# State attention of the third layer: an unrolled schedule over eight head pairs in place of a loop over four quads

## What was changed

The function is rewritten. The loop over quads becomes straight code over eight pairs, run as ten steps; a step p issues the attention of pair p, the q, k and slot projections of pair p + 1, and the norm, transposes and output product of pair p - 1, interleaved. v and g of one pair (256 + 256 columns) are made in four parts inside its own step. Besides:

- The slot scores take one product instead of three (high, low parts and bias are stacked on the partitions of one operand), the low-rank product moves into the same block.
- The weights for one pair, `pb`, are no longer a block matrix padded with zeros: each head's 64 slots sit on half of the partitions, and the `w2` and second `o` products use 64 rows at `tile_position=(64 * a_, 0)`.
- The softmax isn't divided by its row sum; the sum is squared and put into the eps of the output norm. The root is exp(-0.5 ln x).
- Rotary: the cosine product is written back into the bank, the sum reads the bank; v and g leave PSUM on ACT; the gate is one DVE operation per head and half, and POOL applies the norm factor.

Order of PE in a step, after:

```diff
-                slot_scores(0)
-                project(0, 0)
-                for p in range(2):
-                    for c in range(1, 4):
-                        project(p, c)
...
+            low_rank()
+            pe.wait_ge(zeroed, 1)
+            for p in range(-1, len(PAIRS) + 1):
+                turn_slots(p, 0)
+                turn_slots(p, 1)
+                turn_keys(p, 0, 0)
+                turn_keys(p, 0, 1)
+                scores(p, 0, 0)
+                scores(p, 0, 1)
+                slot_scores(p + 1)
+                values(p, 0)
+                turn_keys(p, 1, 0)
+                turn_keys(p, 1, 1)
+                scores(p, 1, 0)
+                scores(p, 1, 1)
+                values(p, 1)
+                key_states(p, 0)
+                key_states(p, 1)
+                turn_out(p - 1, 0, 0)
+                turn_out(p - 1, 0, 1)
+                values(p, 2)
+                slot_sums(p, 0)
+                turn_out(p - 1, 1, 0)
+                turn_out(p - 1, 1, 1)
+                slot_sums(p, 1)
+                values(p, 3)
+                value_states(p, 0)
+                value_states(p, 1)
+                out_product(p - 1, 0, 0)
+                turn_sums(p, 0)
+                out_product(p - 1, 0, 1)
+                turn_sums(p, 1)
+                out_product(p - 1, 1, 0)
+                out_product(p - 1, 1, 1)
+                project(p + 1, 0, 0)
+                turn_soft(p, 0)
+                project(p + 1, 0, 1)
+                turn_soft(p, 1)
+                project(p + 1, 1, 0)
+                weights(p, 0)
+                project(p + 1, 1, 1)
+                weights(p, 1)
+                project(p + 1, 2, 0)
+                outputs(p, 0)
+                project(p + 1, 2, 1)
+                outputs(p, 1)
+                project(p + 1, 3, 0)
+                project(p + 1, 3, 1)
```

Products that changed shape:

```diff
-                        key = ("w2", p, i)
-                        pe.wait_ge(pb_ready, g * 8 + (4 * p + 2 * (i // 2) + 2))
-                        pe.wait_ge(free[bank_of[key]], at(g, key))
-                        for t in (2 * i, 2 * i + 1):
-                            mm = pe.matmul(bank(key)[:, (t % 2) * 256:(t % 2 + 1) * 256], es[:, t * P:(t + 1) * P],
-                                           pb[:, t, :, :].rearrange("p a t -> p (a t)"), start=True, stop=True)
-                        mm.then_inc(full[bank_of[key]], 1)
-                    for i in range(4):
...
+            def slot_scores(p):
+                if p not in PAIRS:
+                    return
+                pe.wait_ge(slots_split, 2)
+                for h in range(NH):
+                    key = ("s", p, h)
+                    wait_emptied(pe, ("ls", -1, h))
+                    opens(pe, key)
+                    pe.matmul(bank(key)[:, :], slots_w[:, p * P:(p + 1) * P], low[:, half(h)], start=True,
+                              stop=True).then_inc(full[bank_of[key]], 1)
...
+            def weights(p, h):
+                if p not in PAIRS:
+                    return
+                keys = [("w2", p, h, a_) for a_ in range(2)]
+                wait_emptied(pe, ("tq", p, h))
+                opens(pe, keys[0])
+                opens(pe, keys[1])
+                for b in range(4):
+                    tok = slice((4 * h + b) * P, (4 * h + b + 1) * P)
+                    for a_ in range(2):
+                        r = slice(64 * a_, 64 * a_ + 64)
+                        mm = pe.matmul(bank(keys[a_])[:, b * P:(b + 1) * P], es[r, p % 2, tok], pb[r, tok],
+                                       start=True, stop=True, tile_position=(64 * a_, 0))
+                        if b == 3:
+                            mm.then_inc(full[bank_of[keys[a_]]], 1)
+
+            def outputs(p, h):
+                if p not in PAIRS:
+                    return
+                keys = [("o", p, h, a_) for a_ in range(2)]
+                pe.wait_ge(w2_ready, 4 * p + 2 * h + 2)
+                wait_emptied(pe, ("s2", p, h))
+                opens(pe, keys[0])
+                opens(pe, keys[1])
+                for b in range(4):
+                    t = 4 * h + b
+                    for a_ in range(2):
+                        out = bank(keys[a_])[:, b * P:(b + 1) * P]
+                        mm = pe.matmul(out, atw[:, t, a_, :], v[:, t, a_, :], start=True, stop=t == 0)
+                    for a_ in range(2 if t else 0):
+                        r = slice(64 * a_, 64 * a_ + 64)
+                        mm = pe.matmul(bank(keys[a_])[:, b * P:(b + 1) * P], pb[r, t * P:(t + 1) * P], s2[r, t, :],
+                                       start=False, stop=True, tile_position=(64 * a_, 0))
+                        if b == 3:
+                            mm.then_inc(full[bank_of[keys[a_]]], 1)
```

Order of DVE in a step, and the new forms of its operations:

```diff
+            def divide(p, h):
+                if p not in PAIRS:
+                    return
+                key = ("tq", p, h)
+                wait_full(dve, key)
+                dve.tensor_tensor(pb[:, half(h)], bank(key)[:, :], enz[:, p % 2, half(h)],
+                                  ALU.mult).then_inc(frees(key), 1)
...
+            def cosines(p, c, h):
+                if p not in PAIRS:
+                    return
+                k = 8 * p + 2 * c + h
+                key = ("q", p, c, h)
+                dve.wait_ge(swapped, 2 * k + 2)
+                dve.tensor_tensor(bank(key)[:, :], bank(key)[:, :], tab[:, 0, half(h)], ALU.mult).then_inc(times_cos, 1)
+
+            def rotate(p, c, h):
+                if p not in PAIRS:
+                    return
+                k = 8 * p + 2 * c + h
+                key = ("q", p, c, h)
+                dve.wait_ge(times_cos, k + 1)
+                dve.wait_ge(times_sin, k + 1)
+                dve.tensor_tensor(qt[:, c // 2, c % 2, half(h)], bank(key)[:, :], rope[:, k % 3, :],
+                                  ALU.add).then_inc(frees(key), 1)
+
+            def gate(p, h, a_):
+                if p not in PAIRS:
+                    return
+                key = ("o", p, h, a_)
+                dve.wait_ge(squared, 4 * p + 2 * h + a_ + 1)
+                wait_emptied(dve, ("vg", p, 2 * h + 1, 0))
+                dve.tensor_tensor(og[:, tiles(h), a_, :], bank(key)[:, :].rearrange("p (t d) -> p t d", d=DK),
+                                  g[:, p % 2, tiles(h), a_, :], ALU.mult).then_inc(frees(key), 1)
...
+            for p in range(-1, len(PAIRS) + 1):
+                clip(p + 1)
+                sum_slots(p + 1)
+                if p >= 0:
+                    invert(p + 1, 0)
+                add_states("s1", s1, s1_added, p, 0)
+                add_states("s1", s1, s1_added, p, 1)
+                if p >= 0:
+                    invert(p + 1, 1)
+                out_low(p - 1, 0, 0)
+                out_low(p - 1, 0, 1)
+                normalise(p, 0)
+                out_low(p - 1, 1, 0)
+                out_low(p - 1, 1, 1)
+                normalise(p, 1)
+                add_states("s2", s2, s2_added, p, 0)
+                add_states("s2", s2, s2_added, p, 1)
+                shift(p, 0)
+                shift(p, 1)
+                add_out(p - 1, 0, 0)
+                add_out(p - 1, 0, 1)
+                sum_rows(p, 0)
+                sum_rows(p, 1)
+                add_out(p - 1, 1, 0)
+                add_out(p - 1, 1, 1)
+                divide(p, 0)
+                cosines(p + 1, 0, 0)
+                divide(p, 1)
+                cosines(p + 1, 0, 1)
+                rotate(p + 1, 0, 0)
+                rotate(p + 1, 0, 1)
+                cosines(p + 1, 1, 0)
+                cosines(p + 1, 1, 1)
+                rotate(p + 1, 1, 0)
+                rotate(p + 1, 1, 1)
+                cosines(p + 1, 2, 0)
+                gate(p, 0, 0)
+                gate(p, 0, 1)
+                sum_squares(p, 0, 0)
+                sum_squares(p, 0, 1)
+                cosines(p + 1, 2, 1)
+                rotate(p + 1, 2, 0)
+                gate(p, 1, 0)
+                gate(p, 1, 1)
+                sum_squares(p, 1, 0)
+                sum_squares(p, 1, 1)
+                mean_squares(p)
+                rotate(p + 1, 2, 1)
+                cosines(p + 1, 3, 0)
+                cosines(p + 1, 3, 1)
+                rotate(p + 1, 3, 0)
+                rotate(p + 1, 3, 1)
+                if p < 0:
+                    invert(0, 0)
+                    invert(0, 1)
```

ACT, the root and its place in a step:

```diff
+            def root(p):
+                if p not in PAIRS:
+                    return
+                act.wait_ge(mean_sq, 2 * p + 2)
+                act.activation(norm_f[:, :, :], norm_f[:, :, :], ACT.Ln, scale=1.0 / DK).then_inc(rooted, 1)
+                act.wait_ge(rooted, 2 * p + 1)
+                act.activation(norm_f[:, :, :], norm_f[:, :, :], ACT.Exp, scale=-0.5).then_inc(rooted, 1)
...
+                copy_scores(p, 0, 0)
+                copy_scores(p, 0, 1)
+                exp_slots(p + 1)
+                root(p - 1)
+                copy_values(p, 0)
```

(280 more changed lines are left out.)

810 lines of the change are left out of this document (319 added, 491 removed), and 3 rows, old and new, of the table step_uses.

## What the kernel has to compute

```python
def _rope(x, cos, sin):
    x1, x2 = jnp.split(x, 2, axis=-1)
    return jnp.concatenate([x1 * cos - x2 * sin, x2 * cos + x1 * sin], axis=-1)
B, T, D = hidden_states.shape
hs = hidden_states
q = (hs @ Wq.T).reshape(B, T, H, DK)
k = (hs @ Wk.T).reshape(B, T, H, DK)
pos = jnp.arange(T, dtype=jnp.float32)
inv_freq = 1.0 / ROPE_BASE ** (jnp.arange(0, DK, 2, dtype=jnp.float32) / DK)
ang = pos[:, None] * inv_freq[None, :]
cos = jnp.cos(ang)[None, :, None, :]
sin = jnp.sin(ang)[None, :, None, :]
q = _rope(q, cos, sin).transpose(0, 2, 1, 3)
k = _rope(k, cos, sin).transpose(0, 2, 1, 3)
v = (hs @ Wv.T).reshape(B, T, H, DV).transpose(0, 2, 1, 3)
s = hs @ Ws1.T @ Ws2.T + bs2
s = jnp.clip(s, -CLAMP, CLAMP).reshape(B, T, H, M).transpose(0, 2, 1, 3)
z = jax.lax.cumlogsumexp(s, axis=2)
es = jnp.exp(s)
enz = jnp.exp(-z)
scale = DK ** (-0.5)
mask = jnp.tril(jnp.ones((T, T), dtype=bool))
A = jnp.einsum('bhtd,bhjd->bhtj', q, k) * scale
A = jnp.where(mask, A, 0.0)
ok = enz * jnp.einsum('bhtj,bhjm->bhtm', A, es)
qv = jax.nn.softmax(ok, axis=-1)
W2 = jnp.einsum('bhtm,bhjm->bhtj', qv * enz, es)
W2 = jnp.where(mask, W2, 0.0)
o = jnp.einsum('bhtj,bhjd->bhtd', W2, v)
o = o.transpose(0, 2, 1, 3)
g = (hs @ Wg.T).reshape(B, T, H, DV)
o_n = o * jax.lax.rsqrt(jnp.mean(o * o, axis=-1, keepdims=True) + EPS) * g_norm_weight
o_g = o_n * (g * jax.nn.sigmoid(g))
return o_g.reshape(B, T, H * DV) @ Wo.T
```

## Baseline

| what | value |
|---|---|
| median of 3 runs | 3119.86 us (3116.02 to 3133.87) |
| profiled execution | 3116.11 us, span 3114.4 us, mean granted clock 0.896 |
| PE busy over the span | 2630.8 us (84%) |
| DVE / ACT / POOL busy | 1718.6 / 1242.3 / 1259.5 us |

### Profiler output for the unedited kernel

One profiled execution on the slowest core, in us unless ns is written; L12 is line 12 of the kernel. 1 busy time (PEld: TensorE's weight loads), 2 busy tenths in 40 slices (PEclk: granted clock), 3 DMA queues, 4 the chain that ended last, 5 costly groups with the idle time before them and its releaser, 6 DMA issues. The chain is left out here.

```text
span 3114.4 us, 42163 instructions
## 1 busy us (share of the span) xinstructions
PE 2630.8 (84%) x14463; PEld 1771.3 (57%) x14466; DVE 1718.6 (55%) x2332; ACT 1242.3 (40%) x2083; POOL 1259.5 (40%) x1098
## 2 busy tenths in 40 slices
PE   5887899759999999997688686778787877998798
PEld 4444777534444444445544365666676666776576
DVE  3662455556666666633356232666757674554455
ACT  3464233534555555552245422434333332332222
POOL 3000344546888888883200042333242421442133
PEclk7798899878999999998768798989899987998799
DMA  1000111121011110100000011000010000110011
GB/s 45 1 2 7 49 46 35 49 79 33 22 35 35 35 31 18 28 1 27 15 1 1 9 47 45 14 14 22 1 35 0 29 0 22 46 46 24 22 37 43
DMA packets 40560, 81.95 MB, mean 26 GB/s; under 512 B 7904, under 2 KB 22112, under 8 KB 39776
## 3 DMA queue, kind: packets, MB, share of 16 engines
q1 hardware_dynamic: 37824, 76.32, 8.8%
q10 hardware_dynamic: 2592, 3.82, 0.3%
HBM read 60.19 MB, written 3.15 MB: 20 GB/s over the span
## 5 line engine op out<-in xcount | busy, mean ns | idle before, releaser
L1836 DVE TENSOR_REDUCE a1h_mseg<-bank 128x2 f32<-128x1024 f32 x256 | 302.3, 1221 | 188.1 <-PE bank L1601 179.7
L1763 ACT ACTIVATE a1h_prob<-bank 128x512 f32<-128x512 f32 x440 | 247.0, 598 | 192.9 <-PE bank L1657 105.7
L1585 POOL TENSOR_TENSOR a_qk<-a_qk,a1h_prob 128x512 f32<-128x512 f32 x230 | 298.7, 1330 | 52.0 <-ACT a1h_prob L1763 52.0
L63 POOL TENSOR_TENSOR f_wh<-f_raw,ones_r 128x768 fp32r<-128x768 f32 (+1 forms) x74 | 111.3, 1503 | 410.0 <-PE bank L402 373.0
L391 PE MATMUL bank<-x_norm_h,f_wh 128*128 128x512 f32 x592 | 242.7, 410 | 10.3 <-POOL f_wl L359 9.9
L391 PE MATMUL bank<-x_norm_l,f_wh 128*128 128x512 f32 x592 | 238.0, 402 | 0.0
L391 PE MATMUL bank<-x_norm_h,f_wl 128*128 128x512 f32 x592 | 237.4, 401 | 0.0
L600 DVE SCALAR_TENSOR_TENSOR f_tf<-bank,f_bias,f_sg 128x512 f32<-128x512 f32 x148 | 111.0, 750 | 203.3 <-PE bank L391 189.5
L1670 PE MATMUL bank<-a1h_prob,a_v 128*64 128x512 f32 x880 | 215.0, 603 | 0.0
L1655 PE MATMUL bank<-a1h_ql,a1h_k 128*128 128x512 f32 x512 | 203.0, 397 | 0.0
L488 ACT ACTIVATE f_hhi<-f_hf 128x512 fp32r<-128x512 f32 x124 | 78.3, 632 | 272.0 <-DVE f_hf L608 271.8
(11 more groups left out here) (571 smaller groups left out, 6394.8 us busy)
## 6 DMA issues: line engine op xcount, KB each, us to landing
f_raw<-in_l_w_dram SPq DMA_DIRECT2D x66, 385.0 KB, 3.1
a1h_st_q<-a_qk SPq DMA_DIRECT2D x128, 128.0 KB, 2.4
a_qk<-l_keys SPq DMA_DIRECT2D x32, 128.0 KB, 2.7
l2a_vraw<-in_l2a_wvg_dram SPq DMA_DIRECT2D x8, 512.0 KB, 3.8
l2a_qkraw<-in_l2a_wqk_dram SPq DMA_DIRECT2D x32, 128.0 KB, 2.1
f_raw<-in_l_w_dram SPq DMA_DIRECT2D x8, 449.0 KB, 3.4
a1p_raw<-in_l1a_w_dram SPq DMA_DIRECT2D x20, 128.0 KB, 2.0
l_keys<-a_qk SPq DMA_DIRECT2D x4, 512.0 KB, 4.0
```

The source lines that it names most:

```text
L63: return pool.tensor_tensor(dst, src, one.to_broadcast(list(src.shape)), ALU.mult)
L1585: pool.tensor_tensor(out, first, slot_of[t % NP], ALU.add).then_inc(sum_done, 1)
L1763: act.activation(slot_of[t % NP], core.bank[2 + t % 3][:, :], ACT.Exp, scale=scale).then_inc(p_ready, 1)
L1836: dve.tensor_reduce(mseg[:, :, qb, s], spare(("A", n, k))[:, :, :], AX.X, ALU.max).then_inc(a_read, 1)
```

## On the chip

Change in run time: -6.2%.

The changed kernel takes 2931.45 us in the median of 4 runs (2920.74 to 2936.94), the kernel before, in four runs, 3122.93 us (3116.02 to 3133.87): a ratio of 0.938 with a 95% interval of 0.9345 to 0.9416. The profiled execution took 2920.74 us, with a span of 2919.0 us and a mean granted clock of 0.911 (0.896 before).

What follows compares the result with a forecast made beforehand. PE was to become the limit: 60.5 us work plus 3 us waits made 63.5 us per pair, 21 less, times eight 168 us, minus 5 given back; clock gain and added waits about cancel. Predicted 2955 us, range 2900 to 3015.

Steps and rivals of the forecast that it cites:

- The main cause: In the pair loop, the next pair's projections and the last pair's output product fill PE's waits; faster by over 0.5% with 0.95.
- Waits of PE: PE's waits on one pair's own chain, softmax division and gated outputs, about 17 us per pair, with 3 us left.
- The clock: A granted clock above this stretch's 0.91 might add some 10 us of gain; table loads and crossing waits take about as much.
- Half rows: Weights and second output product, 46.4 and 43.3 us over eight pairs, about halve on half the rows: 5.6 us less per pair.
- PE's own work per pair: PE's work per pair falls from 67 us to about 60.5, by 5.6 from half rows and another 1 from slot scores.
- Filling and emptying: Filling the pipeline and the last pair's norm and output, with nothing beside them, give back perhaps 5 us.
- VectorE: DVE work per pair drops from 55 to an estimated 44 us: rotary sum reads a bank, division and v copies go.
- The strongest way to a slower kernel: Four in-order queues wait for each other at every interleaved step: a pair over 86 us, time 3135 us; slower with 0.03.

## Review

### Why the prediction was right, and where its terms were off

- **The main cause.** PE's program now puts another pair's projections and output product into the waits of a pair's own chain. With all the new operations but nothing interleaved the kernel took 3074.63 us, and interleaved 2931.45 us, so the order alone is worth 143 us of the 191 gained. The forecast (2955 us, 2900 to 3015, faster with 0.95) named this cause, and the measured time lies in its range, 24 us below its point.
- **Waits of PE, said to fall from 17 to 3 us per pair.** They fell further, to 0.5: from the second pair to the seventh PE was busy for 348.34 of 351.20 us in six pairs, and its longest wait there was 0.3 us. The order keeps other work in front of nearly every chain.
- **The clock, held to be worth some 10 us for the launch.** This term was too small. From the second pair to the seventh the granted clock was 1.00 (2.4 GHz throughout), against 0.91 before. PE's busy time fell from 67.1 to 58.1 us per pair; the slot scores explain 1.7 us of the 9.0 (19.3 to 5.9 us over the stage) and the half rows nothing, so some 7 us per pair are left for the clock, an estimate. With the new operations kept but nothing interleaved the clock was 0.88 and the busy time 64.7 us per pair, 6.7 more than interleaved, which is the same size. A wait cost twice, once as idle time and again in the work behind it: after a wait of 6.37 us eight transposes took 2.12 us, without one 1.04 us.
- **Half rows, said to take 5.6 us per pair off PE.** This step failed. With these two products put back on all 128 rows and everything else kept, the kernel took 2929.63 us against 2931.45, and seven pairs 406.7 us against 407.4. The 46.4 and 43.3 us that the two groups showed before were not the time that PE would get back by half. The 46.4 us were in part half clock: one pair's products took 5.88 us at a granted clock of 0.62, and 2 x 1.95 us on full rows at the full clock. The 43.3 us ran at the full clock, but their instructions alternate with those of the first `o` product, and the group's busy time counts the overlap: two instructions were busy for 0.39 us and the next two started 0.22 us later. The 14.0 us of the column-split state product, the forecast's evidence for the halving, come from instructions in one uninterrupted batch and have no such overlap in them. The first product gains some 1.0 us per pair at half rows; the second loses 1.15 us, as each of its batches stands between full-row ones (1.06 us per tile against 0.89). That it would gain in an order without this alternation is likely from the batches of the first, but no run tried it.
- **PE's own work per pair, put at 60.5 us.** 58.1 us was measured. The half rows that gave nothing and the clock that gave more than allowed for have opposite signs, so the sum came near by luck; the step came out at 58.5 us where 63.5 was forecast, 5.0 us less, or 40 us over eight pairs.
- **Filling and emptying, said to give back 5 us.** This term was mis-sized: it gave back 23.8 us. The part of the stage outside eight steady pairs grew from 11.3 to 35.1 us. The lead-in of 27.5 us has the first pair's projections in it and runs at a clock of 0.73; the last 27.1 us, with the outputs, norm and output product of the last pair and nothing beside them, run at 0.75 with PE busy for 19.3 us, a wait of 6.4 us for the norm among the rest.
- **VectorE, said to drop from 55 to 44 us per pair.** 42.1 us was measured. Since PE sets the pace, this isn't by itself time of the launch; without the interleaving the new operations together were worth 45 us (3074.63 us against 3119.83 in seven runs of the kernel before), a pair 78.7 us against 84.5: 3.4 us less waiting of PE and 2.4 us less work, of which the slot scores are 1.7. Which of the new operations shortened the waits was not separated.
- **The strongest way to a slower kernel, in-order queues that wait for each other at every interleaved step**, did not come about: PE, which sets the pace, was kept waiting 0.5 us per pair from the second to the seventh.

Two errors, 40 us too slow in the pairs and 19 us too fast at the ends, thus left the stage 21 us below its forecast, and the launch 24 us. That the point came so near is partly luck; that the kernel is faster, and by waits filled, is not.

### To carry to other kernels

Where PE waits in every round of a dependent chain, count such a wait more than once: the idle time and the half clock behind it, here 13.5 and 6.7 us per pair. Take durations for a sum from a stretch at the full clock, since a group's mean mixes both levels, and from the distance between starts where two groups alternate, since the busy time of each counts the overlap with the other. Price a pipeline's first and last rounds, here 23.8 us, as rounds without company, and leave its first round out of a mean per round. In this kernel half-row products saved time in batches of their own kind and lost it where they alternated with full-row ones.

### What was not expected of the hardware

- A batch of eight fp32 products on 64 rows, two heads side by side, took 1.16 us where it took 1.95 us on 128 rows (1.42 against 1.94 us with its borders); alternating with full-row products, half rows were the slower form (1.06 against 0.89 us per tile).
- The function tables of ACT are loaded four times in every pair (Silu, Exp and, for the root, Ln and Exp), 1283 ns each, 41 us over the stage, against 20 loads and 26 us before. From the second pair to the seventh PE never waited for ACT for more than 0.3 us at a time; in the last pair the load between the root's Ln and Exp stands in the chain of the norm, 1.28 of the 6.4 us that PE waits for it.

The root's two loads, as the groups of ACT show them over the stage:

```profile
L2441 ACT ACT_TABLE_LOAD x8 | 10.3, 1283 | 0.1
L2443 ACT ACT_TABLE_LOAD x8 | 10.3, 1283 | 0.1
```
